# Mixture of experts on one core: the last ten token tiles routed to their two chosen experts instead of through all eight

## The diff under test

The tokens of tiles 0 to 5 stay dense: a chunk of four tiles and one of two (256 tokens). The rows of the last ten tiles (2560 token and expert pairs) are sorted by expert into 17 slots of 256 rows in DRAM, at places that are computed on the chip, and each slot goes through one expert. A slot is two units, each with two hidden blocks side by side in one bank; experts' weights are picked by a register. Its outputs are weighted by ScalarE, scattered back to DRAM by GpSimd, and loaded in two halves; the two rows of a token are then added and normalised. In the units VectorE makes the low halves.

```diff
+DENSE = 2
+DT = 6
+ST = NT - DT
+SLOT = 2 * P
+NSLOT = (2 * ST * P + NX * (SLOT - 1)) // SLOT
+UNITS, RT = 2 * NSLOT, 2 * NSLOT
+GROUPS = [range(a, min(a + TPC, RT)) for a in range(0, RT, TPC)]
+ROW = E + 2
+NOWHERE = 1000000.0
+POS_AT = 1
+SCATTER_AT = [4 + i * 24 // (2 * ST) for i in range(2 * ST)]
+DOWN_LAG, OUTPUT_LAG = 4, 5
+ROWS_AT = (8, 12)
...
+    def width(c):
+        return TPC if c == 0 else DT - TPC
...
+            for c in range(DENSE - 1):
+                store(c)
+            sp.wait_ge(scattered, 16 * 2 * ST)
+            for i, group in enumerate(GROUPS):
+                sp.dma_start(xs[:, group.start:group.stop, :], slot_rows[:, group.start:group.stop, :]).then_inc(xs_in[i], 16)
+            store(DENSE - 1)
+            sp.wait_ge(ys_out, 16 * RT)
+            pairs = token_rows.rearrange("(p t k) d -> p t k d", t=ST, k=2)
+            for i, ts in enumerate(halves):
+                sp.dma_start(yt[:, ts, :, :], pairs[:, ts, :, :]).then_inc(yt_in[i], 16)
...
+            def scatter_tokens(i):
+                t, k = divmod(i, 2)
+                if i == 0:
+                    pool.wait_ge(filled, 16)
+                    pool.wait_ge(rows_ready, 2)
+                    pool.wait_ge(tables_ready, 6)
+                    pool.wait_ge(place_ready, 1)
+                nc.gpsimd.indirect_dma_start(sorted_rows, bass.IndirectOffsetOnAxis(place_i[:, k, t:t + 1], 0),
+                                             rows[:, k, t, :], None).then_inc(scattered, 16)
+            def scatter_outputs(n):
+                if n % TPC == 0:
+                    pool.wait_ge(xs_to_ready, n // TPC + 1)
+                pool.wait_ge(ys_ready, n + 1)
+                nc.gpsimd.indirect_dma_start(token_rows, bass.IndirectOffsetOnAxis(xs_to[:, n:n + 1], 0),
+                                             ys[:, n, :], None, bounds_check=2 * ST * P - 1, oob_is_err=False).then_inc(ys_out, 16)
...
+            for c in range(1, DENSE):
                 for n in range(HID):
                     hidden_lo(c, n, False)
+                    if c == DENSE - 1:
+                        for i, at in enumerate(SCATTER_AT):
+                            if at == n:
+                                scatter_tokens(i)
+            for n in range(RT):
+                scatter_outputs(n)
...
+            def high_columns(i):
+                w = slice(0, len(GROUPS[i]) * P)
+                if i >= 2:
+                    act.wait_ge(gu_done, DENSE * HID + 4 * (i - 1))
+                act.wait_ge(xT_done, i + 1)
+                nc.scalar.activation(xT_hi[:, i % 2, w], group_bank(i)[:, w], ACT.Copy).then_inc(xT_hi_ready, 1)
+            def unit_silu(u):
+                act.wait_ge(gu_done, DENSE * HID + u + 1)
+                nc.scalar.activation(sg[:, u % 3, :], unit_banks(u)[0][:, :], ACT.Silu, scale=1.0 / WSCALE).then_inc(sg_ready, 1)
+            def unit_hi(u):
+                act.wait_ge(y_done, DENSE * NX + (u - 8) // 2 * 2 + 2 if u >= 8 else DENSE * NX - 1 + u // 4)
+                act.wait_ge(a32_ready, DENSE * HID + u + 1)
+                nc.scalar.activation(unit_hidden(a_hi, u), a32[:, u % ARING, :], ACT.Copy).then_inc(a_hi_ready, 1)
+            def unit_output(k):
+                act.wait_ge(y_done, DENSE * NX + k + 1)
+                nc.scalar.activation(ys[:, k, :], bank[4][:, 0:E], ACT.Copy, scale=xs[:, k, E + 1:E + 2]).then_inc(ys_ready, 1)
+            high_columns(0)
+            high_columns(1)
+            for u in range(UNITS):
+                unit_silu(u)
+                if u:
+                    unit_hi(u - 1)
+                if u % 4 == 0 and u and u // 4 + 1 < len(GROUPS):
+                    high_columns(u // 4 + 1)
+                if u >= OUTPUT_LAG:
+                    unit_output(u - OUTPUT_LAG)
+                if u == 5:
+                    norm_guess(DENSE - 1)
+            unit_hi(UNITS - 1)
+            for k in range(UNITS - OUTPUT_LAG, UNITS):
+                unit_output(k)
...
+            def positions():
+                dve.wait_ge(tables_ready, 6)
+                dve.wait_ge(position_done, 1)
+                link(nc.vector.tensor_reduce(counts[:, :], position_ps[:, ST * NX:2 * ST * NX].rearrange("p (t e) -> p e t", e=NX), axis=AX.X, op=ALU.add))
+                link(nc.vector.tensor_tensor(grid[:, :, :], counts[:, :, None].broadcast_to([P, NX, NX]),
+                                             thresholds[:, None, :].broadcast_to([P, NX, NX]), ALU.is_gt))
...
+                nc.vector.tensor_copy(place_i[:, :, :], place[:, :, :]).then_inc(place_ready, 1)
...
+            def low_columns(i):
+                group = GROUPS[i]
+                w = slice(0, len(group) * P)
+                dve.wait_ge(xT_hi_ready, i + 1)
+                nc.vector.tensor_tensor(xT_lo[:, i % 2, w], group_bank(i)[:, w], xT_hi[:, i % 2, w], ALU.subtract).then_inc(xT_ready, 1)
...
+            def unit_product(u):
+                dve.wait_ge(a_lo_ready, DENSE * HID + u - ARING + 1)
+                dve.wait_ge(sg_ready, DENSE * HID + u + 1)
+                nc.vector.scalar_tensor_tensor(a32[:, u % ARING, :], sg[:, u % 3, :], 1.0 / WSCALE, unit_banks(u)[1][:, :],
+                                               ALU.mult, ALU.mult).then_inc(a32_ready, 1)
+            def unit_lo(u):
+                dve.wait_ge(a_hi_ready, DENSE * HID + u + 1)
+                nc.vector.tensor_tensor(unit_hidden(a_lo, u), a32[:, u % ARING, :], unit_hidden(a_hi, u), ALU.subtract).then_inc(a_lo_ready, 1)
+            weigh(DENSE - 1, NX - 2, False)
+            low_columns(0)
+            low_columns(1)
+            weigh(DENSE - 1, NX - 1, False)
+            for u in range(UNITS):
+                unit_product(u)
+                if u:
+                    unit_lo(u - 1)
+                if u % 4 == 0 and u and u // 4 + 1 < len(GROUPS):
+                    low_columns(u // 4 + 1)
+                if u == 2:
+                    output_statistics(DENSE - 1)
+                if u == 8:
+                    normalise(DENSE - 1)
+            unit_lo(UNITS - 1)
...
+            for i, ts in enumerate(halves):
+                dve.wait_ge(yt_in[i], 16)
+                flink(nc.vector.tensor_tensor(fin[:, ts, :], yt[:, ts, 0, :], yt[:, ts, 1, :], ALU.add))
+                for t in range(ts.start, ts.stop):
+                    last = nc.vector.bn_stats(fst[:, t, :], fin[:, t, :])
+            flink(last)
+            mean_and_variance(nc, flink, fst, fmean, fvar, fscratch).then_inc(fvar_ready, 1)
+            dve.wait_ge(frstd0_ready, 1)
...
-            with pe.Fori(1, NC) as c:
+            def token_positions():
+                cols = lambda a, b: slice(a * NX, b * NX)
+                pe.wait_ge(tables_ready, 6)
+                pe.wait_ge(both_ready, 1)
+                pe.wait_ge(a32_ready, (DENSE - 1) * HID + POS_AT - 1)
+                ranks, totals = position_ps[:, 0:ST * NX], position_ps[:, ST * NX:2 * ST * NX]
+                nc.tensor.matmul(ranks, tri[:, :], both[:, :, :], start=True, stop=False)
+                for d in range(1, ST):
+                    nc.tensor.matmul(ranks[:, cols(d, ST)], onesf[:, :], both[:, 0:ST - d, :], start=False, stop=(d == ST - 1))
+                nc.tensor.matmul(totals, onesf[:, :], both[:, :, :], start=True, stop=True).then_inc(position_done, 1)
+            for c in range(1, DENSE):
                 for n in range(HID):
+                    if c == DENSE - 1 and n == POS_AT + 1:
+                        token_positions()
+                        pe.wait_ge(place_ready, 1)
                     up(c, n, False)
                     if n == FT - 1:
                         down(c - 1, NX - 1, False)
                     elif n % FT == FT - 1:
                         down(c, n // FT - 1, False)
-            down(NC - 1, NX - 1, False)
+            def transposes(i):
+                pe.wait_ge(xs_in[i], 16)
+                if i == 0:
+                    pe.wait_ge(a32_ready, DENSE * HID - 2)
+                elif i == 2:
+                    pe.wait_ge(weigh_done, DENSE * NX)
+                elif i > 2:
+                    pe.wait_ge(xT_ready, i)
+                for j, n in enumerate(GROUPS[i]):
+                    mm = nc.tensor.transpose(group_bank(i)[:, j * P:(j + 1) * P], xs[:, n, 0:E], ident[:, :])
+                mm.then_inc(xT_done, 1)
+            def unit_up(u, weights):
+                if u % 4 == 0:
+                    pe.wait_ge(xT_ready, u // 4 + 1)
+                if u == 2:
+                    pe.wait_ge(xT_ready, 2)
+                before = DENSE * HID + u - 3 if u >= 3 else max(m for m in range(DENSE * HID) if m % HID % 3 == u)
+                pe.wait_ge(a32_ready, before + 1)
+                ts = slice(u // 2 % 2 * SLOT, (u // 2 % 2 + 1) * SLOT)
+                x_hi, x_lo = (a[:, u // 4 % 2, ts] for a in (xT_hi, xT_lo))
+                for dst, hi, lo in zip(unit_banks(u), (keep["wgT_hi"], keep["wuT_hi"]), (keep["wgT_lo"], keep["wuT_lo"])):
```

(152 more changed lines are left out.)

68 lines of the change are left out of this document (44 added, 24 removed).

## The program it belongs to

```python
pi = _sinkhorn(-(xf @ gate_W.T))
_, top_idx = jax.lax.top_k(pi, 2)
g = jnp.einsum('nd,efd->enf', xf, W_gate)        # 8 experts, 512 hidden
u = jnp.einsum('nd,efd->enf', xf, W_up)
y = jnp.einsum('enf,edf->end', jax.nn.silu(g) * u, W_down)
for k in range(2):                               # weight: column k of pi
    out = out + y[top_idx[:, k], n_ar] * pi[:, k:k + 1]
...
x = x + _layernorm(ffn(_layernorm(x)))
```

## Baseline

| | before |
|---|---|
| median of 3 runs | 1483.08 us (1482.76 to 1484.8) |
| the profiled execution, its span | 1482.9 us, 1481.1 us |
| PE, DVE, ACT, POOL busy in the span | 95%, 81%, 71%, 70% |
| granted TensorE clock, mean | 0.987 |
| matmuls in 1400 to 1464 us (most of one chunk) | 573, busy 62.20 us |
| longest wait of ScalarE after 1275 us | 6.1 us, for the last variance |

### Its profile

One profiled execution on the slowest core, in us unless ns is written; L12 is line 12 of the kernel. 1 busy time (PEld: TensorE's weight loads), 2 busy tenths in 40 slices (PEclk: granted clock), 3 DMA queues, 4 the chain that ended last, 5 costly groups with the idle time before them and its releaser, 6 DMA issues. The chain is left out here.

```text
span 1481.1 us, 23556 instructions
## 1 busy us (share of the span) xinstructions
PE 1412.3 (95%) x8781; PEld 662.1 (45%) x8781; DVE 1193.6 (81%) x2192; ACT 1046.6 (71%) x1202; POOL 1038.8 (70%) x542
## 2 busy tenths in 40 slices
PE   6899999999999999999999999999999399899997
PEld 3433444444444444444444444444444266465664
DVE  5788888888888888888888888888877768756464
ACT  5777777777777877777777778777767354556564
POOL 2955979788897979797888979797700034555554
PEclk9999999999999999999999999999999789999999
DMA  1030322222130303222222303032021000000000
GB/s 41 1 72 18 77 43 44 43 44 51 43 72 15 72 16 78 40 47 43 44 55 39 72 15 72 15 78 72 15 65 57 1 1 1 1 9 7 0 7 8
DMA packets 29218, 55.34 MB, mean 37 GB/s; under 512 B 12984, under 2 KB 13760, under 8 KB 25536
## 3 DMA queue, kind: packets, MB, share of 16 engines
q0 software_dynamic: 4032, 29.36, 9.6%
q1 hardware_dynamic: 25088, 24.68, 7.1%
HBM read 23.50 MB, written 1.17 MB: 17 GB/s over the span
## 5 line engine op out<-in xcount | busy, mean ns | idle before, releaser
L777 DVE TENSOR_TENSOR probs<-score_pv_ps,shift 128x512 f32<-128x512 f32 x1024 | 664.9, 686 | 150.9 <-PE score_pv_ps L624 150.8
L732 ACT ACTIVATE probs<-probs,cb_all 128x1024 f32<-128x1024 f32 x512 | 587.8, 1148 | 177.2 <-DVE probs L777 173.9
L622 PE MATMUL score_pv_ps<-q_hi,kc_hi 128*128 128x512 f16 x1024 | 389.5, 380 | 1.7 <-DVE probs L777 0.9
L623 PE MATMUL score_pv_ps<-q_lo,kc_hi 128*128 128x512 f16 x1024 | 388.1, 379 | 0.0
L624 PE MATMUL score_pv_ps<-q_hi,kc_lo 128*128 128x512 f16 x1024 | 388.1, 379 | 0.0
L695 ACT ACTIVATE dif_abs<-max_ps 128x1024 f32<-128x1024 f32 x248 | 252.0, 1016 | 83.2 <-PE max_ps L580 80.4
L760 DVE CUSTOM_DVE_ANT_0 dif_abs<-max_ps,dif_abs 128x1024 f32<-128x1024 f32 x248 | 301.1, 1214 | 0.2 <-ACT dif_abs L695 0.2
L897 POOL TENSOR_TENSOR a_lo<-a,a_hi 128x512 f16<-128x512 f32 x128 | 148.1, 1163 | 124.8 <-ACT a_hi L960 117.8
L516 POOL TENSOR_TENSOR wdT_lo<-probs,wdT_hi 128x2048 f16<-128x2048 f32 x51 | 209.1, 4100 | 4.3
L516 POOL TENSOR_TENSOR wuT_lo<-probs,wuT_hi 128x2048 f16<-128x2048 f32 x50 | 205.1, 4101 | 4.2
L622 PEld LDWEIGHTS score_pv_ps<-q_hi,kc_hi 128*128 128x128 f16 x1024 | 99.6, 97 | 175.1 <-issue 45.8
(11 more groups left out here) (205 smaller groups left out, 1683.6 us busy)
## 6 DMA issues: line engine op xcount, KB each, us to landing
kc_scratch<-kc_scratch POOLq DMA_DIRECT2D x28, 1024.0 KB, 7.4
shift<-shift_rows SPq DMA_DIRECT2D x60, 256.0 KB, 3.8
kc_scratch<-L_ffn_W_down SPq DMA_DIRECT2D x2, 1024.0 KB, 5.3
x<-L_attn_query SPq DMA_DIRECT2D x4, 256.0 KB, 3.8
out<-x SPq DMA_DIRECT2D x4, 256.0 KB, 2.4
shift_rows<-negmax SPq DMA_DIRECT2D x60, 2.0 KB, 1.4
taps_all<-L_attn_conv_w SPq DMA_DIRECT2D x8, 3.0 KB, 2.2
w_raw<-L_attn_Wq SPq DMA_DIRECT2D x1, 64.0 KB
```

What stands on the lines that cost most here:

```text
L622: nc.tensor.matmul(dst, kc_hi[:, h % 3, ks], q_hi[:, qs], start=True, stop=False)
L623: nc.tensor.matmul(dst, kc_hi[:, h % 3, ks], q_lo[:, qs], start=False, stop=False)
L732: nc.scalar.activation(two, two, ACT.Exp, bias=cb_all[:, 0, h:h + 1], scale=1.0 / SQD).then_inc(exp_done, 1)
L777: nc.vector.tensor_tensor(probs[:, (h * NT + kt) % PRING, c, :], score_bank(h, s), shift[:, par, c, :], ALU.add).then_inc(sub_done, 1)
```

## On the chip

Slower: a run takes 2.2% more time than it did.

The changed kernel takes 1515.14 us (median of four, 1513.14 to 1517.18) against 1483.92 us in the same session: ratio 1.0219, 95% interval 1.0203 to 1.0236. The forecast was 1478 us, 1452 to 1508. The profiled span is 1513.7 us, 32.6 us longer.

What follows compares the result with a forecast made beforehand. PE was taken to set the time; its work falls by 90 us, of which 46 + 4 + 6.5 + 11 + 5 + 11 = 84 come back, giving 1478 us, range 1452 to 1508 (faster 0.50, within 0.2% 0.12, slower 0.38).

Steps and rivals of the forecast that it cites:

- TensorE's work falls by 90 us: Replaced dense work: three chunks cost 188 us; the 256-token chunk 31.5 and 34 units 67, so PE's work falls 90 us.
- The round trip costs 1.6 us in each of 29 units, 46 us: Units: the down product waits for ACT's copy of the previous one, issued behind silu and conversion; 1.6 us, 46 in all.
- A unit takes 3.5 us: Units: with the wait for ACT's copy, one unit takes 3.5 us, not 2.0.
- sentence on the other side: Units: PE idles 45%; registers, address arithmetic or granted clock below 1.0 add 0.8 us each, giving 1506 us; slower 0.38.
- TensorE's clock, which the main sum left at full speed: Units: matmuls priced at full clock, 0.108 us per 256-wide one; a lower clock appeared only as a way to 1506 us.
- Positions, 6.5 us: Computing row places: eleven small matmuls and some ten linked DVE operations while PE waits, 6.5 us.
- GpSimd adds 11 us in the second chunk: Second chunk: 20 scatters beside 23 subtractions make 33 us on POOL where PE needs 23, adding 11 us.
- The layernorm of the first chunk inside the second, put at nothing: Second chunk: the forecast had no term for this layernorm; it counted 31.5 us of matmuls and 6.5 us for positions.
- 5 us to the first unit: Before the first unit: slots must be scattered, loaded and transposed, 5 us.
- The tail is 11 us longer: After the last gate/up matmul: four serial down/copy rounds, scatter, 1.3 MB load and ten tiles' statistics make about 27 us, 11 more.

## Looking back

### Why the prediction was wrong

It named the mechanism that decides the outcome and sized it rightly, but left most of what came on top of it out of its sum. The main cause of the slower kernel is the order on ScalarE: the output product of a unit writes one bank, and ScalarE empties that bank only after the silu of the unit that TensorE has just computed and one conversion. With that copy put ahead of the silu and nothing else changed, the kernel took 1446.16 us instead of 1515.14, and 37 us less than before the change (1483.13): the saving in matmuls was there and was spent on this round trip and on what it brought along.

Four kernels take the units' stage apart, from its first silu to its last. With the copy first it takes 69.3 us. With the round trip, but the experts' weights fixed when the program is built, 114.5 us at a granted clock of 1.00. With the round trip, the registers and the waits filled with matmuls, 125.0 us at 0.99. In the changed kernel, 142.0 us at 0.81. The round trip cost 45.2 us, the registers (with one short stretch at the lower clock) 10.5 us, the clock 17.0 us.

Step by step, as forecast and as measured:

- **TensorE's work falls by 90 us.** Borne out for the units: with the copy first, all 34 pass in 69.3 us at full clock, with TensorE busy 68.52 of 70 us. The forecast for their matmuls was 67 us.
- **The round trip costs 1.6 us in each of 29 units, 46 us.** Right: the trace shows 1.55 us of idle time up to the copy in most units, and the two kernels at full clock differ by 45.2 us (the one with the copy first reads registers too, at no visible cost).
- **A unit takes 3.5 us.** Wrong, 3.96 us at full clock. The missing part is mainly the register that picks the expert's weights: after each wait the 12 matmuls of the output product take 0.93 us instead of 0.67. With every slot sent through expert 0, so that no register is read, a unit took 3.69 us. The forecast named registers only in its sentence on the other side.
- **TensorE's clock, which the main sum left at full speed.** This is the step that failed most. The granted clock was 0.81 in the units' stage; matmuls of 256 columns started 0.21 us apart in some stretches, 1.2 GHz, instead of 0.11. With 11 matmuls whose result nothing reads in most of the waits it was 0.99, the stage fell from 142.0 to 125.0 us and the kernel took 1501.73 us. The clock thus cost 17 us, and filling the idle time removed it. It was not a sure cost: with fixed weights the same wait of 1.55 us, in units 0.27 us shorter, left the clock at 1.00. A stage that was forecast to leave TensorE idle 45% of the time should have had some of that price in its main sum. The Trainium skill (TensorE: Matmul & The Clock Gate, "A second HAM failure mode: psum-queue depth-cycling") describes a like case, a TensorE that idles briefly between groups of matmuls as it cycles through PSUM and whose clock swings between its two levels. The changed kernel's trace agrees, with waits of 1.55 us and a granted clock of 0.81; the kernel with fixed weights had the waits without the swing.
- **Positions, 6.5 us** (the matmuls and VectorE steps that compute each row's place). A little low: TensorE's next gate/up matmul started 7.8 us after the first position matmul, and ran at the lower clock for 4.6 us more. The clock was at that level already when the positions began.
- **GpSimd adds 11 us in the second chunk.** Nearly right there. A pair of scatter and subtraction took 1.86 us against 1.57 (scatter 0.98 for 1, subtraction 0.68 for 0.57, and 0.17 us between the two). With the subtractions on VectorE the chunk was 12.4 us shorter and the kernel took 1494.89 us.
- **The layernorm of the first chunk inside the second, put at nothing.** Even with the subtractions off GpSimd, the second chunk took 46.0 us where matmuls and positions were forecast at 38. Eight blocks around the layernorm's two table loads of 1.28 us took 14.1 us instead of 7.9, 6.2 us more. The rest was not taken apart; the positions and the low clock behind them had a part in it.
- **5 us to the first unit.** 10.8 us between the silus of the last block and of the first unit. In the chain of waits, 2.31 us pass from the last scatter's issue to its landing, 3.80 us until the first load has landed, then four transposes, and their split into high and low halves. When the scatters ended early it was 4.9 us, so their late end cost 5.8 us: the term was close, but the work between the two silus was not in it.
- **The tail is 11 us longer.** About right: 28.0 us after the last silu against 15.3, 12.7 more.

The misses add up to about the error: 17 us of clock and 8 of registers (29 x 0.27) in the units, some 9 in the second chunk (58.4 against 31.5 + 6.5 + 11) and some 6 at the step to the units are 40 us; from 1478 to 1515 it is 37. The silus do not cut the time exactly where the forecast's terms do, so the 3 us between are not assigned. The sentence on the other side, 1506 us by registers or clock, had the two right causes and let them act as one term of 0.8 us a unit; they acted together, (142.0 - 117) / 29 = 0.86 us, and the chunk's misses came on top.

### What to carry to other kernels

Where one PSUM bank carries an output from unit to unit, look at what stands ahead of the copy that empties it in that engine's order: work that needs TensorE's newest result makes a round trip of every unit, and an old result should be copied before a new one is awaited. Price the idle time of TensorE as time, and give the clock a chance of its own: here a wait of 1.55 us in units of 3.96 us came with matmuls at half rate in stretches, 17 us in all, and the same wait in units of 3.69 us with none. Less work on a stage's limiting engine is worth only what the chain of small waits leaves of it, so sum those waits per unit before the matmuls. A narrower stage also leaves less time in which its neighbour's work can hide: the layernorm of the first chunk lengthened eight blocks of the 256-token chunk from 7.9 to 14.1 us.

### What the runs showed of the hardware that was not expected

- Matmuls whose result nothing reads made the kernel faster, 1501.73 against 1515.14 us: the granted clock of the units' stage rose from 0.81 to 0.99.
- The granted clock differed between kernels of nearly the same rhythm: units of 3.96 us with a 1.55 us wait had a granted clock of 0.81, units of 3.69 us with the same wait 1.00. The same unit code in the kernel with the second chunk's subtractions on VectorE had 0.89. Why these differ was not settled.
- Weights picked by a register cost 0.27 us per unit of 24 matmuls after a wait and nothing visible when TensorE never stopped (12 matmuls in 0.67 us in both).
- A GpSimd scatter of 128 rows holds the engine for 0.98 us and lands after about 2.2 us. The Trainium skill (DMA: Bandwidth & Descriptors, "Latency and other measured facts") gives about 1 us to the first byte of a DMA that GpSimd issues, and puts it down to GpSimd's work of emitting it. The 0.98 us for which the engine is held fit that; no run here shows the first byte.
